# The attention input loaded turned, and the late rows of the scan stage normalised by ScalarE

### What does this kernel compute?

```python
def _L0_attn_ref(x, Wq, bq, Wk, bk, Wv, bv, Wo, bo, rel_emb):
    ...
    q = heads(x @ Wq + bq)
    k = heads(x @ Wk + bk)
    v = heads(x @ Wv + bv)
    scores = jnp.clip(jnp.einsum('bhid,bhjd->bhij', q, k) / math.sqrt(dh), -100000.0, 100000.0)
    scores = scores + jnp.einsum('bhid,ijd->bhij', q, rel_pos)
    attn = jax.nn.softmax(scores, axis=-1)
    ...
    return ctx @ Wo + bo

def _L0_ffn_ref(x, w_gate, b_gate, W1, b1, W2, b2):
    ...
    out = y[route_idx, jnp.arange(n)] * route_p[:, None]

def _L1_attn_ref(x, W_in, conv_w, conv_b, W_x, W_dt, b_dt, A_log, Dp, W_out):
    ...
    _, hs = jax.lax.associative_scan(combine, (deltaA, BX), axis=1)
    y = jnp.einsum('bldn,bln->bld', hs, Cm) + Dp * xc
    return y * jax.nn.silu(z) @ W_out.T

x = _layernorm(x + _L0_attn_ref(...))
x = _layernorm(x + _L0_ffn_ref(...))
x = _layernorm(x + _L1_attn_ref(...))
x = _layernorm(x + _L1_ffn_ref(...))
```

### Which lines change?

The host also hands the input over turned, one 128 x 256 array per sequence, and it is loaded into a double-buffered `xT`; the two transposes and the copy per sequence are gone. In the scan stage VectorE forms only a shift (minus mean times inverse deviation) for each late group and ScalarE normalises its rows. Late groups 4 to 7 are gathered into `gated`, and into the last buffers of `xc` and `sz`, in place of the buffers of the scan's states, and are summed at steps 2 to 5. The first measuring of the feed-forward's input moves from step ALL - 7 to ALL - 4.

```diff
...
         head_sel = sb("head_sel", [P, HP, DH])
-        x_st = sb("x_st", [P, TPB, D])
-        xT = sb("xT", [P, L])
+        xT = sb("xT", [P, 2, L])
         qT = sb("qT", [P, L])
...
                 def load_x(b):
-                    sp.dma_start(x_st[:], x[bass.ds(b * L, L), :].rearrange("(t p) d -> p t d", p=P)).then_inc(x_in, 16)
+                    sp.dma_start(xT[:, b % 2], x_turned[b]).then_inc(x_in[b % 2], 16)
...
                         load_x(0)
-                        sp.wait_ge(xt_ps, 1)
                         load_x(1)
...
                         if real(b + 2):
-                            sp.wait_ge(xt_ps, b + 2)
+                            sp.wait_ge(v_ps, b + 1)
                             load_x(b + 2)
...
-                def turned_x(b):
-                    act.wait_ge(xt_ps, b + 1)
-                    after(act, v_ps, b)
-                    nc.scalar.copy(xT[:], ps_m[:, 0, :]).then_inc(xt_sb, 1)
-
                 def query(b):
...
                     if first:
-                        turned_x(0)
                         query(0)
-                        turned_x(1)
                     for u in range(UN):
...
                                 evac(lb, lp, lu, hh)
-                        if u == 7 and real(b + 2):
-                            turned_x(b + 2)
                         if u == 1 and not last:
...
-                def turn_x(b):
-                    pe.wait_ge(x_in, 16 * (b + 1))
-                    after(pe, v_sb, b)
-                    for t in range(TPB):
-                        last = nc.tensor.transpose(ps_m[:, 0, t * P:(t + 1) * P], x_st[:, t], ident[:])
-                    last.then_inc(xt_ps, 1)
-
                 def turn_x1(s, place):
...
                 def project(b):
-                    pe.wait_ge(xt_sb, b + 1)
-                    nc.tensor.matmul(ps_m[:, 0, :], wq_sb[:], xT[:], start=True, stop=True)
-                    nc.tensor.matmul(ps_m[:, 1, :], wk_sb[:], xT[:], start=True, stop=True).then_inc(qk_ps, 1)
+                    pe.wait_ge(x_in[b % 2], 16 * (b // 2 + 1))
+                    after(pe, v_sb, b)
+                    nc.tensor.matmul(ps_m[:, 0, :], wq_sb[:], xT[:, b % 2], start=True, stop=True)
+                    nc.tensor.matmul(ps_m[:, 1, :], wk_sb[:], xT[:, b % 2], start=True, stop=True).then_inc(qk_ps, 1)
...
                     for t in range(TPB):
-                        last = nc.tensor.matmul(ps_m[:, 0, t * D:(t + 1) * D], xT[:, t * P:(t + 1) * P], wv_sb[:],
+                        last = nc.tensor.matmul(ps_m[:, 0, t * D:(t + 1) * D], xT[:, b % 2, t * P:(t + 1) * P], wv_sb[:],
                                                 start=True, stop=True)
...
                     if first:
-                        turn_x(0)
                         project(0)
                         values(0)
-                        turn_x(1)
                         scores(0, 0, 0)
...
                             routing.count(nc, pe, 0, ps_m[:, 1, 2 * E * TPB:2 * E * TPB + 2 * E])
-                        if u == 7 and real(b + 2):
-                            turn_x(b + 2)
                         if u == 7 and not first:
...
         LATE = NT // SLICE - EARLY
-        late_y = hs[:].rearrange("p b j t -> p (b j t)").rearrange("p (q k d) -> p q k d", q=LATE, k=SLICE)
+        rows_of = lambda t: t.rearrange("p (k d) -> p k d", d=D)
+        late_y = [rows_of(hs[:, i, 2 * j:2 * j + 2].rearrange("p j t -> p (j t)")) for i in range(2) for j in range(2)]
+        late_y += [rows_of(gated[:, i].rearrange("p h t -> p (h t)")) for i in range(2)]
+        late_y += [rows_of(xc[:, 3].rearrange("p h t -> p (h t)")), rows_of(sz[:, 3])]
         late_stats = res[:].rearrange("p t d -> p (t d)")[:, 0:LATE * SLICE * 6].rearrange("p (q k s) -> p q k s", q=LATE, k=SLICE)
         late_rstd = sb("late_rstd", [P, LATE, SLICE])
+        late_shift = sb("late_shift", [P, LATE, SLICE])
+        late_shift_ok = sem("late_shift_ok")
         half = sb("half_s", [P, SLICE])
...
                         pool.wait_ge(routing.y_out, 16 * (SLOT_TILES // RG))
-                    routing.gather(nc, late_y[:, k], EARLY + k)
+                    routing.gather(nc, late_y[k], EARLY + k)
                 GATHERED = {-20: (0, 1), -18: (2,), -17: (3,), -4: (4, 5, 6), -3: (7,)}
-                DEVIATED = {-17: (0,), -16: (1,), -8: (2,), -5: (3,), -4: (4,), -3: (5,), -1: (6,), 1: (7,)}
+                DEVIATED = {-17: (0,), -16: (1,), -8: (2,), -5: (3,), 3: (4,), 4: (5,), 5: (6,), 6: (7,)}
...
                     act.wait_ge(conv_ps, q + 1)
+                    if q == 3:
+                        act.wait_ge(routing.summed, 2 * (EARLY + LATE))
                     after(act, sum_ps, UNITS * (q - 3) if q > 3 else 0)
...
                     last.then_inc(x3_ok, 1)
+
+                def late_rows(k):
+
+                    q = EARLY + k
+                    x = x_all[:, q * SLICE:(q + 1) * SLICE]
+                    act.wait_ge(late_shift_ok, k + 1)
+                    for t in range(SLICE):
+                        last = nc.scalar.activation(x[:, t], x[:, t], ACT.Identity, bias=late_shift[:, k, t:t + 1], scale=late_rstd[:, k, t:t + 1])
+                    last.then_inc(routing.rows_ok, 1)
+
+                NORMED = {0: (0,), 1: (1,), 2: (2,), 3: (3,), 7: (4,), 8: (5,), 9: (6,), 10: (7,)}
...
                         ffn_scalar(act, "first x")
+                    for k in NORMED.get(s, ()):
+                        late_rows(k)
                     if (q := due(s, 22)) is not None:
...
                     x = x_all[:, q * SLICE:(q + 1) * SLICE]
-                    routing.sums(nc, dve, late_y[:, k], x, q, late_stats[:, k], late_mv[:, k])
-
-                def late_rows(k):
-
-                    q = EARLY + k
-                    x = x_all[:, q * SLICE:(q + 1) * SLICE]
-                    dve.wait_ge(routing.e_rstd_ok, q + 1)
-                    for t in range(SLICE):
-                        last = nc.vector.tensor_scalar(x[:, t], x[:, t], late_mv[:, k, t, 0:1], late_rstd[:, k, t:t + 1], ALU.subtract, ALU.mult)
-                    last.then_inc(routing.rows_ok, 1)
-
-                SUMMED = {-16: (0, 1, 2), -9: (3,), -4: (4,), -3: (5,), -1: (6,), 1: (7,)}
-                NORMED = {-9: (0, 1), -8: (2,), -2: (3,), 2: (4,), 3: (5,), 4: (6,), 5: (7,)}
+                    routing.sums(nc, dve, late_y[k], x, q, late_stats[:, k], late_mv[:, k])
+
+                def late_shifts(k):
+
+                    dve.wait_ge(routing.e_rstd_ok, EARLY + k + 1)
+                    nc.vector.scalar_tensor_tensor(late_shift[:, k], late_mv[:, k, :, 0], -1.0, late_rstd[:, k], ALU.mult, ALU.mult).then_inc(late_shift_ok, 1)
+
+                SUMMED = {-16: (0, 1, 2), -9: (3,), 2: (4,), 3: (5,), 4: (6,), 5: (7,)}
+                SHIFTED = {-9: (0, 1), -8: (2,), -2: (3,), 5: (4,), 6: (5,), 7: (6,), 8: (7,)}
...
                         residual(q)
-                    if s == ALL - 7:
+                    if s == ALL - 4:
                         dve.wait_ge(d_saved, 16 * CH * ROUNDS)
...
                         late_sums(k)
-                    for k in NORMED.get(s, ()):
-                        late_rows(k)
+                    for k in SHIFTED.get(s, ()):
+                        late_shifts(k)
                 ffn_weights(dve, 0)
...
         "x": np.asarray(inputs["L0_attn_x"]).reshape(N, D),
+        "x_turned": np.asarray(inputs["L0_attn_x"]).reshape(B, L, D).transpose(0, 2, 1),
         "wq": inputs["L0_attn_Wq"], "bq": np.asarray(inputs["L0_attn_bq"]).reshape(D, 1),
...
```

More of the change, by code:

```diff
@@ L255, in relative_row, with attention @@
     return min(max(r, 0), 2 * MAX_SEQ - 2)
-def attention(nc, x, wq, bq, wk, bk, wv, bv, wo, bo, rel_tab, x1_all, routing, arena, w_gate, b_gate, packed_w):
+def attention(nc, x, x_turned, wq, bq, wk, bk, wv, bv, wo, bo, rel_tab, x1_all, routing, arena, w_gate, b_gate, packed_w):
     sem = nc.alloc_semaphore
@@ L311, in attention @@
         q_dram = nc.dram_tensor("q_dram", [2, P, L], FP32).ap()
-        (weights_in, masks, zeroed, x_in, x_all_in, xt_ps, xt_sb, qk_ps, q_sb, k_sb, v_ps, v_sb,
+        (weights_in, masks, zeroed, x_all_in, qk_ps, q_sb, k_sb, v_ps, v_sb,
          q_saved, q_c_in, q_blk_ok, q_rel_ok) = (sem(n) for n in
-            ("weights_in", "masks", "a_zeroed", "x_in", "x_all_in", "xt_ps", "xt_sb", "qk_ps", "q_sb", "k_sb", "v_ps", "v_sb",
+            ("weights_in", "masks", "a_zeroed", "x_all_in", "qk_ps", "q_sb", "k_sb", "v_ps", "v_sb",
              "q_saved", "q_c_in", "q_blk_ok", "q_rel_ok"))
@@ L321, in attention @@
             ("post_chain", "var_ok", "xb_ok", "pool_chain", "a_x1_ok"))
+        x_in = [sem(f"x_in{par}") for par in range(2)]
         WEIGHTS = 9
```

### What does the profiler show before the change?

How to read it: one execution, slowest core, us unless ns; L and a number is a source line. 1 busy time by engine, 2 the same in 40 slices (tenths; PEclk the granted TensorE clock), 3 DMA queues, 4 the chain that set the end, 5 groups by cost and what they waited for, 6 DMA issues and landing times. The chain is left out here.

```text
span 2416.0 us, 62276 instructions
## 1 busy us (share of the span) xinstructions
PE 2159.8 (89%) x23041; PEld 1469.9 (61%) x23041; DVE 2008.1 (83%) x4692; ACT 1856.1 (77%) x5081; POOL 1511.2 (63%) x1153
## 2 busy tenths in 40 slices
PE   6999999999999999998984799999999999767786
PEld 3666666666666666657983466666666666435554
DVE  4777777777777877765686999999999999989995
ACT  4778777778777777774664699999999999735553
POOL 3343433443433455541377799999999999855663
PEclk9999999999999999998997899999999999878888
DMA  3011011111000011022325688888888898600000
GB/s 95 20 24 24 18 21 24 22 24 24 19 21 20 13 25 28 21 73 84 93 84 145 138 190 190 189 189 189 190 190 190 187 194 184 145 10 14 18 18 22
DMA packets 216943, 203.40 MB, mean 84 GB/s; under 512 B 79649, under 2 KB 145730, under 8 KB 216642
## 3 DMA queue, kind: packets, MB, share of 16 engines
q1 hardware_dynamic: 212546, 191.02, 35.2%
q0 software_dynamic: 4096, 8.40, 1.2%
HBM read 167.38 MB, written 31.98 MB: 83 GB/s over the span
## 5 line engine op out<-in xcount | busy, mean ns | idle before, releaser
L1270 POOL TENSOR_TENSOR hs<-hs,c_rep 128x1024 f32<-128x1024 f32 x256 | 601.7, 2373 | 27.6 <-DVE hs L1484 27.4
L1484 DVE TENSOR_TENSOR_SCAN hs<-decay,ps_bx 128x1024 f32<-128x1024 f32 x256 | 576.0, 2271 | 1.2 <-PE ps_bx L1643 0.6
L518 ACT ACTIVATE probs<-neg_s,neg_max 128x256 f32<-128x256 f32 x1024 | 511.9, 502 | 67.2 <-DVE neg_max L609 66.8
L609 DVE CUSTOM_DVE_ANT_0 neg_s<-clipped,ps_rel 128x256 f32<-128x256 f32 x1024 | 369.0, 417 | 167.8 <-DVE clipped L598 138.8
L1405 ACT ACTIVATE decay<-rep,a_sb 128x255 f32<-128x255 f32 x1024 | 431.8, 498 | 30.4 <-DVE hs L1484 26.4
L526 ACT COPY probsT<-ps_T 128x512 f32<-128x512 f32 x512 | 294.8, 576 | 163.4 <-PE ps_T L771 163.4
L598 DVE TENSOR_SCALAR clipped<-ps_qk 128x1024 f32<-128x1024 f32 x256 | 312.1, 1219 | 88.7 <-PE ps_qk L747 83.9
L1643 PE MATMUL ps_bx<-ident_s,w_bx 128*128 128x128 f32 x2048 | 278.2, 280 | 102.7 <-DVE hs L1484 40.1
L1643 PEld LDWEIGHTS ps_bx<-ident_s,w_bx 128*128 128x128 f32 x2048 | 234.5, 143 | 150.9 <-DVE hs L1484 63.5
L747 PE MATMUL ps_qk<-kT,arena 64*128 64x256 f32 x2048 | 293.2, 405 | 5.5 <-DVE clipped L598 3.5
L758 PE MATMUL ps_rel<-rel_sb,arena 64*32 64x256 f32 x8192 | 281.5, 383 | 6.0 <-POOL arena L422 6.0
(11 more groups left out here) (263 smaller groups left out, 3847.5 us busy)
## 6 DMA issues: line engine op xcount, KB each, us to landing
rep<-d_dram SPq DMA_DIRECT2D x128, 1024.0 KB, 7.8
q_c<-q_dram SPq DMA_DIRECT2D x512, 8.0 KB
d_dram<-delta SPq DMA_DIRECT2D x64, 128.0 KB, 2.7
rows_by_expert<-cum SPq DMA_DIRECT2D x20, 256.0 KB, 2.3
rows<-rows_by_expert SPq DMA_DIRECT2D x20, 256.0 KB
outputs_by_expert<-y_st SPq DMA_DIRECT2D x20, 256.0 KB, 2.3
arena<-in_moe_packed_w SPq DMA_DIRECT2D x1, 4624.0 KB, 15.1
x_st<-in_attn_x SPq DMA_DIRECT2D x32, 128.0 KB, 2.1
```

The source lines that it names most:

```text
L518: last = nc.scalar.activation(probs[:, u % 2, n], neg_s[:, u % 2, n], ACT.Exp, scale=-1.0, bias=neg_max[:, u % 2, n:n + 1], accum_out=row_ ...
L609: last = nc.vector.tensor_tensor_reduce(out=neg_s[:, u % 2, n], in0=clipped[:, u % 4, hh, c], in1=ps_rel[:, c, hh], scale=-1.0, scalar=3.0 ...
L1270: nc.gpsimd.tensor_tensor(hs[:, g % HB], hs[:, g % HB], c_rep[:, q % 3].unsqueeze(1).to_broadcast([P, CT, L]), ALU.mult).then_inc(prod_ok, 1)
L1484: nc.vector.tensor_tensor_scan(hs[:, g % HB].rearrange("p j t -> p (j t)"), decay[:, g % 4].rearrange("p j t -> p (j t)"), ps_bx[:, g % 2] ...
```

### How fast was the old version?

| what | us |
|---|---|
| median of three runs | 2417.49 |
| profiled execution | 2417.76 (its span 2416.0) |
| attention, 400 to 800: busy PE, DVE, ACT, POOL | 400.00, 302.92, 317.28, 164.01 |
| first scans, 1326 to 1372: busy PE, DVE, ACT, POOL | 31.14, 45.83, 25.41, 28.61 |
| scan, 1500 to 1990: busy PE, DVE, ACT, POOL | 445.59, 486.15, 487.55, 479.94 |

### What did the forecast say?

The prediction took TensorE to bound attention and VectorE to set the start of the scan stage. It summed 12 us for transposes, 1 for the start and 7 for the late groups to 20 us: 2397 us, range 2387 to 2407.

### Faster or slower?

New time over old: 0.9961, so close to no change.

After the change the kernel takes 2407.31 us (median of six runs, 2405.76 to 2407.60). The kernel before, run beside it, took 2416.55 us (six runs, 2412.93 to 2418.12). The ratio is 0.9961 [0.995, 0.9972]: 9.4 us faster, between 6.8 and 12.1. The profiled execution took 2407.38 us, its span 2405.6 against 2416.0 us, so 10.4 us have to be found in the two traces.

A forecast was written before the change was run, and what follows sets the result against it.

The forecast's parts named there:

- the term of 12 us: Attention: two transposes per sequence leave TensorE's path, worth 9 to 14 us over 32 sequences, taken as 12.
- the term of 7 us: Scan stage, late groups: eleventh scan 8 to 10 us earlier, less one or two given back by ScalarE.
- the one of zero: Feed-forward's first measuring, three units later: work only shifts within VectorE's order, counted as nothing.
- the price of a pair of transposes: Attention, TensorE: a pair costs 0.27 us at the rate of long runs, or 0.44 us as recorded.
- TensorE sets the pace of attention: Attention: TensorE is busy for all 400 us from 400 to 800 us, VectorE for 303 and ScalarE for 317.
- the sign: Direction of the change: faster; chance of faster by over 0.2% was put at 0.92.
- the microsecond at the start: Before attention's first sequence: the copy saved on ScalarE is on the path there, about 1 us.
- the eleventh scan was to come 8 to 10 us earlier: Scan stage: the eleventh scan, at 1371.93 us before, was expected 8 to 10 us earlier.
- not before about 1325: Scan stage: third scan can't come before about 1325 us, as GpSimd issues sixteen gathers before the second sequence's input.
- one or two were allowed: Scan stage: ScalarE, taking 32 rows at 0.48 us, 15 us, was expected to give back one or two us.
- The rival in which the sums are held up by GpSimd at some 5 us a group: Scan stage: sums held up, ScalarE's 15 us wholly on the path, about 2424 us; slower by over 0.2%: chance 0.03.

### Why was the prediction wrong?

The prediction was 20 us faster, 2397 us with 2387 to 2407 as the range: 12 us for the transposes taken out of attention, 1 for its start, 7 for the late groups in the scan stage and nothing for the moved measuring. The kernel became 9.4 us faster, 2407.31 us. Faster was right; the terms of 12 and 7 us were too large, and the one of zero was too small.

**The main cause of the gain is attention.** TensorE sets its pace, and two transposes and their place leave each sequence: the period falls from 32.95 to 32.77 us. That is 0.18 us times 31 = 5.6 us, and the first query starts 1.1 us earlier (12.47 for 13.60). Less some 1.6 us that a lower granted clock cost in one sequence, this makes about the 5.0 us by which attention ended earlier in the profiled execution, half of the 10.4 us between the spans. The attention part put alone into the kernel before gave 8.2 us (5.1 to 11.6).

**The step that failed in attention is the price of a pair of transposes, which the prediction put at 0.27 to 0.44 us.** Both figures were divisions of recorded busy time. 0.44 us is the span of a group of two, of which the last 0.16 us lie under the group behind it (the next started 0.28 us after it). And a group that is gone leaves its neighbour to pay: the four matmuls behind it went from 0.61 to 0.71 us. What the path had was the distance between the starts on either side, 0.82 us before and 0.64 after: 0.18 us won. Doubling the pair in the kernel before moved the period by 0.21 us: even a marginal pair does not cost 0.27. That TensorE sets the pace of attention, the sign, and the microsecond at the start were right; the term of 12 us should have been 5.6.

**In the scan stage the eleventh scan was to come 8 to 10 us earlier; it came 5.6 us earlier** (from the stage's beginning). The first scan came 13.8 us earlier, and the prediction rightly did not count that: the third had to wait for its input, which GpSimd makes behind its sixteen gathers, until 1320.74 us, or 1325.8 when the 5.0 us of attention are put back, as forecast (not before about 1325). The failed piece is what came after. From the third scan to the eleventh VectorE had 15.1 us of rows before (each group from its start to that of the next operation); now it has four sums, 15.2 us (three of 2.9 and one of 6.6, held up by GpSimd), and 2.1 us of shifts. The stretch went from 38.3 to 40.6 us: VectorE's freed time was spent on work moved into the same place. With only the rows moved to ScalarE and the sums left at their old steps, most of them ahead of the first scan, the stretch was 26.6 us and the kernel took 2407.78 us, 8.0 us less than before; with the sums moved as well, the late part gave 1.7 us (between -0.7 and +3.9 us).

**ScalarE gave back 4.3 us, where one or two were allowed.** Three groups of late rows, 1.64 or 1.65 us each, fall behind the first gate, and before ScalarE's work for the second sequence's step size is done: 4.9 us more on an engine that is busy 487.6 of 490 us soon after. VectorE waits 4.46 us for it at 1380.73 us, and from the first gate to the second it takes 28.65 us for 24.36. With the rows of groups 4 to 7 cut to one column of one tile that stretch was 24.28 us and the kernel took 2403.77 us. The Trainium skill, "Perfetto Trace Analysis", section "Optimizing Scalar/DVE Operations", says that handing some work to ScalarE may make sense when VectorE is saturated; the trace agrees as far as VectorE goes (26.6 for 38.3 us), and ScalarE, near its own limit, took 4.3 us of it back. The rival in which the sums are held up by GpSimd at some 5 us a group happened in one group of four, with 3.7 us. In all, the term of 7 us was 1.3 in the profiled pair.

**The move of the measuring was counted as nothing; alone it gave 4.4 us** (ratio 0.9982 [0.9973, 0.9991]). The reason given, that work is only shifted within VectorE's order, is true, and TensorE's wait for VectorE was shifted with it: 4.1 us for a gate before, 4.85 us for a scan after. But the order is not free of cost: with the measuring behind that gate, the last two sequences take 0.9 us less in every trace, 0.5 us of VectorE's idle time and 0.3 us of its busy time, and the stretch after the last gate takes up to 1.3 us less where the clock is granted higher. The rest of the 4.4 is not located, and its cause stays open.

The three parts alone add up to 8.2 + 1.7 + 4.4 = 14.3 us, and the whole gave 9.4 (6.8 to 12.1). The intervals of the parts are wide enough to cover that; of the gap, the profiled executions show 1.6 us that the clock took in attention and 1.3 us at its start (the second query came at 39.74 us in the whole change and at 38.47 with the attention part alone), and neither follows an edit.

So of the 10.4 us between the profiled executions, 5.0 came in attention, 1.3 in the first two sequences of the scan, and 4.1 at its end and behind it. Of these 4.1, 0.9 before the last gate come with the moved measuring in every trace, and the 1.3 behind it in two of three. Another 1.0 is the 30th sequence, ahead of the moved measuring: its period was 25.9 us in the kernel before, 26.0 with the measuring alone moved, and 24.8 to 25.0 in the six others, so it follows no part of the change. The last 0.9 lie in the feed-forward, within what it varies by.

### What carries over to other kernels?

Price an instruction group that is to go by the distance between the starts of its neighbours, not by its recorded span, and look at what the group behind it will pay in its place (0.44 us recorded, 0.28 from start to start, 0.18 won). When work is taken off a saturated engine, list what else the same change moves into the freed place and how full the engine is that takes it: here the sums filled VectorE's gap and ScalarE handed 4.3 us back, while the rows alone were worth 8.0 us. Work that is shifted within the order of a full engine takes the waits of its neighbours along (4.1 us of TensorE's for a gate became 4.85 us for a scan); ask what the full engine itself no longer loses, here 0.9 us, and measure such a move alone before it is counted as nothing.

### What did the runs show of the hardware?

- The clock after a short pause of TensorE was not the same in all executions. In the 27th sequence of attention it waits 2.15 or 2.16 us for VectorE in all eight profiles; the eight matmuls behind the pause then took 1.13 or 1.14 us in five of them (1.00 granted in the attention part alone) and 1.43, 1.63 and 1.98 us in three (0.67 in the whole change). That was worth some 1.6 us between kernels whose attention is the same code (36.62 and 36.55 us for 35.00).
- After the last scan, with some 12 us of work in 22, the granted clock was 0.53 before and 0.77 with the measuring moved, and 47 and 48 matmuls kept TensorE busy for 12.74 and 10.90 us. It does not follow the move alone: with ScalarE's rows cut it was 0.61, though the measuring was moved there too.
- A VectorE operation of 128 x 4 elements (late group 5's shift), 0.13 to 0.30 us for the three others of groups 4 to 7, took 1.84 us at 1352.12 us, beside two products of GpSimd that ran from 1349.28 for 4.66 us: size does not save an operation from being held up.
